# One product per head through device memory, two banks used in turn, and an earlier class stage

### What is the reference?

```python
pooled = x.reshape(Bb, Cc, n, K, n, K).sum(axis=(3, 5))
h = einsum('bcij,ce->bije', pooled, channel_weights)       # 196 tokens x 192
h = h + attn(layernorm(h))      # 12 heads of 16; relu of causal scores in place of softmax
h = h + ffn(layernorm(h))
# ffn: tokens 6..195: gelu(x @ fc1.T + b) @ fc2.T + b, hidden 768
#      tokens 0..5 (class tokens): a gate picks one of two routes, each
#      gelu(x @ atom_in.T + b) @ atom_out.T + b of two of five atoms
```

### What does the change do?

G is made once per image, two slots' worth of columns (`g_product` with b for the image): A is laid out with all heads side by side, without the repeated rows, so two matmuls of 196 columns make all 12 heads. ScalarE copies the bank to a high f16 part and VectorE takes the low part as the difference. Both are written to device memory (`write_g`, 8 transfers) and read back with heads along the columns and each part on as many partitions as the scores need (`read_g`, 4 transfers), into a `g_stack` of two images. The G bank is no longer G's alone: it and the bank `m_ps` are used in turn by G and the five other small products. Prefetch and pooling start 14 slots earlier, with a ring of 7 in place of 6, where the sums by ScalarE write their unused output over the pixels. In the setup the head matrices are made with four wide products (three matmuls each) in place of 24, and A from a masked block. In the class stage the gate's load, the gate's arithmetic, the transposes of the class tokens and the first atom's hidden products are moved into the slots of the last blocks, into other banks.

```diff
-RING = 6
+RING = 7
...
-S0_RING, S1_RING, H2_RING, GELU_RING = 10, 5, 3, 4
+S0_RING, S1_RING, H2_RING, GELU_RING = 10, 5, 4, 4
...
-HALVE, SUM = -38, -35
-U_SLOT, UT_SLOT, W_SLOT, VAR_SLOT, PN_SLOT, PT_SLOT = -19, -18, -16, -15, -14, -12
-H2_SLOTS, STAT2_SLOT = (26, 28), 32
-XHAT_SLOTS, XT_SLOTS = (32, 33), (37, 39)
+HALVE, SUM = -52, -49
+U_SLOT, UT_SLOT, W_SLOT, VAR_SLOT, PN_SLOT, PT_SLOT = -32, -32, -30, -29, -27, -24
+H2_SLOTS, STAT2_SLOT = (27, 28), 32
+XHAT_SLOTS, XT_SLOTS = (32, 33), (37, 40)
...
-FC2_SLOTS = (46, 48, 53, 56)
+FC2_SLOTS = (46, 48, 54, 56)
...
-G_LEAD = 3
-HEADS_SLOT, A_SLOT, WEIGHTS_SLOT = -30, -23, -14
+G_SLOT, G_OUT_SLOT, G_IN_SLOT = -17, -15, -9
+G_MEM = 4
+HEADS_SLOT, A_SLOT, WEIGHTS_SLOT = -44, -37, -28
...
+GATE_SLOTS = (792, 796, 802, 810, 813)
+NORM_SLOT, EXP_SLOT = 803, 811
+CT_SLOT, CH_SLOT, GATE_SLOT = 803, 811, 782
...
-M_BEFORE = dict(zip(M_ORDER[1:], M_ORDER))
+M_BEFORE = dict(zip(M_ORDER[2:], M_ORDER))
+M_BANK = {turn: i % 2 for i, turn in enumerate(M_ORDER)}
...
+        m_banks = [m_ps, g_ps]
...
-        g_hi = sb("g_hi", [128, 2, 2 * TOK], F16)
-        g_stack = sb("g_stack", [128, 3, 2 * TOK], F16)
+        g_parts = sb("g_parts", [128, 2, 2, 2 * TOK], F16)
+        g_stack = sb("g_stack", [128, 2, PAIRS * TOK], F16)
+        g_mem = nc.dram_tensor("g_mem", (G_MEM, 4, HD, PAIRS, TOK), F16).ap()
...
+            def write_g(b):
+
+                sp.wait_ge(g_split, b + 1)
+                wait(sp, g_in[b % 2], 16 * 4 * (b // 2 - G_MEM // 2 + 1))
+                for t in range(2):
+                    for j in range(2):
+                        dst = g_mem[b % G_MEM, 2 * j + t, :, :, :].rearrange("c p n -> p c n")
+                        sp.dma_start(dst[0:4], g_parts[64 * j:64 * j + 64, b % 2, t, 0:TOK]).then_inc(g_out[b % 2], 16)
+                        sp.dma_start(dst[4:6], g_parts[32 * j:32 * j + 32, b % 2, t, TOK:2 * TOK]).then_inc(g_out[b % 2], 16)
+
+            def read_g(b):
+
+                sp.wait_ge(g_out[b % 2], 16 * 8 * (b // 2 + 1))
+                wait(sp, k1_full, QUADS * (b - 1))
+                for i in range(4):
+                    src = g_mem[b % G_MEM, i, :, :, :].rearrange("c p n -> c (p n)")
+                    sp.dma_start(g_stack[32 * i:32 * i + 32, b % 2, :],
+                                 src.unsqueeze(0).broadcast_to([2, HD, PAIRS * TOK])).then_inc(g_in[b % 2], 16)
...
+                if s == GATE_SLOT:
+                    sp.wait_ge(h2_full, 2 * NBLK)
+                    sp.dma_start(gate_w, d["gate"].partition_broadcast(128).rearrange("p (n e) -> p n e", e=EMB)).then_inc(gate_in, 16)
...
-            def copy_g_hi(u):
-                act.wait_ge(g_full, u + 1)
-                wait(act, g_split, u - 1)
-                a.activation(g_hi[:, u % 2, :], g_ps[:, 0:2 * TOK], ACT.Copy).then_inc(g_hi_set, 1)
+            def copy_g_hi(b):
+                act.wait_ge(g_full, b + 1)
+                wait(act, g_out[b % 2], 16 * 8 * (b // 2))
+                a.activation(g_parts[:, b % 2, 0, :], turn_ps("g", b)[:, 0:2 * TOK], ACT.Copy).then_inc(g_hi_set, 1)
...
-                    ins = a.activation(unused[:, c, :], x_ring[:, n % RING, c * PIX:(c + 1) * PIX], ACT.Copy,
+                    pixels = x_ring[:, n % RING, c * PIX:(c + 1) * PIX]
+                    ins = a.activation(pixels, pixels, ACT.Copy,
...
-            for h in range(HEADS):
-                qb = (s_ps[1], 64 * h) if h < 8 else (k1_ps, 64 * (h - 8))
-                kb = (k1_ps, 256 + 64 * h) if h < 4 else (y_ps, 64 * (h - 4))
-                head_t(qb[0][0:HD, qb[1]:qb[1] + 64], h * HD)
-                head_t(kb[0][0:HD, kb[1]:kb[1] + 64], EMB + h * HD)
...
+            for o, rows in ((0, 128), (1, 64)):
+                head_columns(s_ps[1][0:rows, 64 * o:64 * o + 64], 128 * o, rows, 64)
+                head_columns(k1_ps[0:rows, 64 * o:64 * o + HD], EMB + 128 * o, rows, HD)
...
-            def g_product(u):
-                wait(pe, g_split, u)
-                if u == 0:
+            def g_product(b):
+                if b == 0:
                     pe.wait_ge(setup_v, A_DONE)
-                b = 2 * u // PAIRS
                 pe.wait_ge(p_stack_set, ((b + 1) * TOK - 1) // BT + 1)
                 c = b % IMGS * TOK
-                for j in range(2):
-                    pair = (2 * u + j) % PAIRS
-                    ins = mm(g_ps[:, j * TOK:(j + 1) * TOK], a_stack[:, pair * 128:(pair + 1) * 128], p_stack[:, 0, c:c + TOK])
+                for o in range(2):
+                    ins = mm(turn_ps("g", b)[:, o * TOK:(o + 1) * TOK], a_stack[:, o * 128:(o + 1) * 128], p_stack[:, 0, c:c + TOK])
                 ins.then_inc(g_full, 1)
...
-                return g_stack[:, s // 2 % 3, s % 2 * TOK + lo:s % 2 * TOK + hi]
+                return g_stack[:, s // PAIRS % 2, s % PAIRS * TOK + lo:s % PAIRS * TOK + hi]
...
-                pe.wait_ge(g_split, s // 2 + 1)
+                b = s // PAIRS
+                c = b % IMGS * TOK
+                pe.wait_ge(g_in[b % 2], 16 * 4 * (b // 2 + 1))
...
+                if s == CT_SLOT:
+                    class_columns()
+                if s == CH_SLOT:
+                    pe.wait_ge(ct_set, 1)
+                    pe.wait_ge(cls_w_in, 16 * 6)
+                    pe.wait_ge(relu1_set, SLOTS // 2)
+                    pe.wait_ge(g_split, NIMG)
+                    atom_hidden(0)
...
-                if g_at(s, G_LEAD) is not None:
-                    g_product(g_at(s, G_LEAD))
...
-            def split_g(u):
-                dve.wait_ge(g_hi_set, u + 1)
-                wait(dve, k1_full, u - 2)
-                v.scalar_tensor_tensor(g_stack[:, u % 3, :], g_hi[:, u % 2, :], neg_lo[:, 0:1],
-                                       g_ps[:, 0:2 * TOK], ALU.mult, ALU.add).then_inc(g_split, 1)
+            def split_g(b):
+                dve.wait_ge(g_hi_set, b + 1)
+                v.tensor_tensor(g_parts[:, b % 2, 1, :], turn_ps("g", b)[:, 0:2 * TOK], g_parts[:, b % 2, 0, :],
+                                ALU.subtract).then_inc(g_split, 1)
```

More of the change, by code:

```diff
@@ L121, in image_at, with a_column @@
     return b if r == 0 and 0 <= b < NIMG else None
-def g_at(s, lead):
-    u = (s + lead) // 2
-    return u if (s + lead) % 2 == 0 and 0 <= u < NU else None
+def a_column(h):
+    o, pair, j = h // 8, h // 2 % 4, h % 2
+    return 128 * o + (64 if o == 0 else 32) * j + HD * pair
 def ring_pieces(lo, hi):
@@ L304, in vit_tower_kernel @@
         b_out = sb("b_out", [128, NATOM, EMB], F32)
-        c_hid = [hid32[:, i * MT * 3 * 128:(i + 1) * MT * 3 * 128].rearrange("p (m n) -> p m n", m=MT) for i in range(2)]
+        c_hid = [hid32[:, i * MT * BT:i * MT * BT + MT * 3 * 128].rearrange("p (m n) -> p m n", m=MT) for i in (1, 0)]
         c_acc = o_tok[:, :, :].rearrange("p a n -> p (a n)")[:, 0:NCLS * EMB].rearrange("p (n e) -> p n e", n=NCLS)
@@ L439, in _ @@
             for s in range(FIRST_SLOT, LAST_SLOT):
-                n = half_at(s, SUM)
-                if n is not None and n + RING < NHALF:
-                    load_x(n + RING)
+                b = image_at(s, G_IN_SLOT)
+                if b is not None:
+                    read_g(b)
+                b = image_at(s, G_OUT_SLOT)
+                if b is not None:
+                    write_g(b)
+                for late in (0, 1):
+                    n = half_at(s - late, SUM)
+                    if n is not None and by_act(n) == late and n + RING < NHALF:
+                        load_x(n + RING)
                 if s == HEADS_SLOT:
@@ L458, in _ @@
                                      h2_tok[r:r + n, b % H2_RING, k * EMB:(k + 1) * EMB]).then_inc(cls_out, 16)
+                if s == GATE_SLOT:
+                    sp.wait_ge(h2_full, 2 * NBLK)
+                    sp.dma_start(gate_w, d["gate"].partition_broadcast(128).rearrange("p (n e) -> p n e", e=EMB)).then_inc(gate_in, 16)
+                if s == first_slot(NBLK - 1) + H2_SLOTS[1] + 3:
+                    sp.wait_ge(h2_full, 2 * NBLK)
+                    for i in range(MT // 2):
+                        rows = slice(HID // 2 + 128 * i, HID // 2 + 128 * i + 128)
+                        sp.dma_start(a_out_late[i], d["a_out_t"][rows, :]).then_inc(late_in, 16)
                 if s == first_slot(NBLK - 1) + SUM + 2 * HPB:
                     load_class_weights()
-            sp.wait_ge(h2_full, 2 * NBLK)
-            sp.dma_start(gate_w, d["gate"].partition_broadcast(128).rearrange("p (n e) -> p n e", e=EMB)).then_inc(cls_w_in, 16)
             for i in range(2):
@@ L603, in copy_v, with copy_columns, hidden_gelu @@
                 ins.then_inc(v_set, 1)
+            def copy_columns():
+                act.wait_ge(y_full, NIMG)
+                act.wait_ge(ct_full, 1)
+                for ps, c, k, n0, nn in CT_PARTS:
+                    ins = a.activation(cx_t[0:EH, k, n0:n0 + nn, :],
+                                       ps[0:EH, c:c + nn * 128].rearrange("p (n b) -> p n b", n=nn), ACT.Copy)
```

(147 more changed lines are left out.)

162 lines of the change are left out of this document (59 added, 103 removed).

### What did one profiled run look like?

How to read it: one execution, slowest core, us unless ns; L and a number is a source line. 1 busy time by engine, 2 the same in 40 slices (tenths; PEclk the granted TensorE clock), 3 DMA queues, 4 the chain that set the end, 5 groups by cost and what they waited for, 6 DMA issues and landing times.

```text
span 1512.1 us, 49035 instructions
## 1 busy us (share of the span) xinstructions
PE 1378.7 (91%) x17854; PEld 1050.2 (69%) x17854; DVE 1276.7 (84%) x2751; ACT 1152.0 (76%) x3152; POOL 1094.0 (72%) x1132
## 2 busy tenths in 40 slices
PE   7177999999999999999999999999999999999978
PEld 3145677777777777777777777777777777787667
DVE  2889998999989989989899999999999989887242
ACT  1257888878888888988888888888898888876531
POOL 3565978878778888787887977888788787753410
PEclk9988999999999999999999999999999999999999
DMA  7677776777777767777677777776777877660010
GB/s 257 266 291 258 240 259 226 250 250 247 250 242 258 267 231 248 251 258 267 229 245 249 254 256 239 236 268 235 249 251 245 273 232 245 241 189 19 23 53 16
DMA packets 89892, 342.70 MB, mean 227 GB/s; under 512 B 9897, under 2 KB 37559, under 8 KB 89336
## 3 DMA queue, kind: packets, MB, share of 16 engines
q1 hardware_dynamic: 89656, 339.56, 66.6%
HBM read 318.48 MB, written 19.86 MB: 224 GB/s over the span
## 4 chain that ended last, share of the span: by engine, by line
PE 52%; DVE 20%; issue 13%; ACT 12%; POOL 2%; DMA 1%; DVEq 0%; ACTq 0%; SPq 0%; POOLq 0%
PE f_ps L688 25%; PE y_ps L688 11%; PE s_ps L688 6%; DVE st L1032 5%; DVE g_stack L1026 4%; DVE pooled L1058 3%; PE g_ps L688 3%; ACT unused L581 2%; DVE st L1038 2%; PE k_ps L688 2%; ACT xhat L646 2%; PE m_ps L688 2%; ACT gelu L568 2%; ACT hid L569 2%; DVE y_t L1048 2%
## 5 line engine op out<-in xcount | busy, mean ns | idle before, releaser
L479 POOL TENSOR_TENSOR x_ring<-x_ring 128x768 f32<-128x768 f32 x294 | 533.4, 1820 | 41.1 <-DMA x_ring<-in_x 40.5
L1032 DVE SCALAR_TENSOR_TENSOR st<-s_ps,mask_k 128x392 f32<-128x392 f32 x768 | 424.8, 553 | 38.2 <-PE s_ps L688 37.5
L532 POOL TENSOR_TENSOR hid<-gelu,hid 128x512 f16<-128x512 f32 x294 | 339.3, 1162 | 42.4 <-ACT hid L569 42.3
L688 PE MATMUL f_ps<-w_hi,hid 128*128 128x192 f16 x2352 | 322.9, 246 | 0.7 <-issue 0.6
L688 PE MATMUL f_ps<-w_lo,hid 128*128 128x192 f16 x1176 | 289.2, 246 | 0.0
L560 ACT ACTIVATE g_hi<-g_ps 128x392 f16<-128x392 f32 x384 | 190.4, 496 | 116.1 <-PE g_ps L688 114.6
L1058 DVE TENSOR_REDUCE pooled<-x_ring 128x6 f32<-128x768 f32 x294 | 275.4, 939 | 2.9 <-POOL x_ring L479 2.8
L1026 DVE SCALAR_TENSOR_TENSOR g_stack<-g_hi,neg_lo,g_ps 128x392 f16<-128x392 f16 x384 | 234.5, 611 | 33.7 <-ACT g_hi L560 33.0
L688 PE MATMUL s_ps<-g_stack,p_stack 128*128 128x196 f16 x1536 | 254.0, 251 | 9.6 <-DVE st L1032 8.6
L581 ACT ACTIVATE unused<-x_ring 128x256 f16<-128x256 f32 x588 | 236.3, 409 | 3.7 <-DMA x_ring<-in_x 3.7
L688 PE MATMUL f_ps<-x_hi,w_hi 128*128 128x512 f16 x588 | 223.9, 381 | 4.5 <-ACT hid L569 4.1
(11 more groups left out here) (173 smaller groups left out, 2283.8 us busy)
## 6 DMA issues: line engine op xcount, KB each, us to landing
x_ring<-in_x SPq DMA_DIRECT2D x392, 768.0 KB, 5.8
out<-o_tok SPq DMA_DIRECT2D x49, 384.0 KB, 7.3
x_ring<-in_a_in_t SPq DMA_DIRECT2D x2, 1440.0 KB, 12.1
cx<-xhat SPq DMA_DIRECT2D x124, 4.5 KB
ch<-h_tok SPq DMA_DIRECT2D x124, 4.5 KB
a_out_early<-in_a_out_t SPq DMA_DIRECT2D x1, 1440.0 KB, 18.4
a_out_late<-in_a_out_t SPq DMA_DIRECT2D x1, 1440.0 KB, 20.2
y_t<-in_gate SPq DMA_DIRECT2D x1, 1152.0 KB, 6.1
```

Of the source, the lines that this page charges most:

```text
L479: p.tensor_tensor(w[:, :, 0:PIX // 2], w[:, :, 0:PIX // 2], w[:, :, PIX // 2:PIX], ALU.add).then_inc(x_halved, 1)
L532: p.tensor_tensor(hid[:, b % 2, 1, m, :], gelu32[:, n % GELU_RING, :], hid[:, b % 2, 0, m, :], ALU.subtract).then_inc(hid_set, 1)
L688: return nc.tensor.matmul(o, lhs_t, rhs, start=start, stop=stop)
L1032: v.scalar_tensor_tensor(st0[:, s % S0_RING, :], s_ps[s % 2][:, 0:2 * TOK], 0.0, mask_k0[:, :], ALU.max, ALU.mult).then_inc(relu0_set, 1)
```

### How fast was the old version?

| what | value |
|---|---|
| time, median of 3 | 1515.09 us (1514.32 to 1515.47) |
| the profiled execution's own time | 1513.93 us |
| its span | 1512.1 us |
| TensorE matmul busy | 1378.7 us (91%) |
| VectorE busy | 1276.7 us (84%) |
| ScalarE busy | 1152.0 us (76%) |
| GpSimd busy | 1094.0 us (72%) |
| main DMA queue | 89,656 packets, 339.56 MB, 66.6% of 16 engines' span |
| granted TensorE clock, mean | 0.99 of full |

### What was expected?

TensorE was taken to set the pace, with DMA bounding the gain. From 1515 us, 44 (TensorE work), 45 (idle time and bubbles) and 9 (class stage) were subtracted, giving 1417 us, between 1372 and 1466.

### Did it help?

The kernel now needs 45.9% more time.

The changed kernel takes 2212.32 us (2208.36 to 2212.73) against 1515.24 us, a ratio of 1.4593 with a 95% interval of 1.4572 to 1.4614: slower, where 1417 us had been forecast. Its profiled execution has a span of 2206.2 us.

What follows compares the result with a forecast made beforehand.

Steps and rivals of the forecast that it cites:

- the DMA as the next limit: Round trip of G: 0.45 MB more per image, 1.35 us at 335 GB/s atop 7.7 us, so 9.05 us per image.
- The rival that was named: Writes of G: each 392-byte row holds a DMA engine 100 ns, 11.0 us per image, kernel near 1600 us; slower had 0.06.
- the work taken off TensorE, ScalarE and VectorE: Products of G: 512 matmuls fewer, about 44 us of TensorE; fewer evictions and splits free about 127 us ScalarE, 156 us VectorE.
- the 9.6 us of the prediction: Time per image that goes with the forecast sum, just above the 9.05 us of DMA per image.
- its own work: TensorE's matmuls for the products: two per image in place of six, 512 fewer in all, worth about 44 us.
- its idle time: TensorE in the steady stretch: idle 5%, 66 us over 1316 us; 45 us of idle time and bubbles was to go.
- The front: Start of the kernel: 14 more slots of prefetch against four wide head products replacing 24 small ones, put equal, at 0.
- The class stage: End of the kernel: 6.10 us gate-transfer wait and about a quarter of 12.29 us of hidden products go, 9 us.

### Why was the prediction wrong?

The prediction saw the DMA as the next limit, but took the new transfers at the rate of the whole: 0.45 MB per image at 335 GB/s, 1.35 us on top of 7.7 us, 9.05 us per image. That is the step that failed. It holds only if the bytes spread over all 16 DMA engines as the image loads do. Here they did not: the writes' access patterns have 4 or 2 steps outermost and the reads' a repeat of 2, and each transfer ran on so many engines and no more. So two engines carried 16 rows of every transfer beside their share of the images. By an estimate from the packets' mean times that is 128 rows of 392 bytes at 28.9 ns, 64 of 2352 at 97 ns and 24.5 of 6144 at 234 (the median) to 282 ns, about 16 us per image. An image took 15.77 us in place of 10.32 us, while the mean share of the DMA engines stood at 0.56, and for 30% of the time exactly two packets were in progress.

**The main cause, shown:** with nothing changed but the order of the dimensions, so that 16 or more is outermost (the same 12 transfers, rows and bytes), the kernel took 1750 us in place of 2212 us: 462 of the 697 us lost came back, and exactly two packets were in progress for 2% of the time. With only the writes put in that order it took 1951 us, with 22%. The packets count the engines: the kernel with the order changed has exactly 160 packets of 4 bytes per image more than the one it was made from, as 12 x 16 is 160 more than the sum of 4 or 2 over the 12 transfers, 32. The Trainium skill states this rule in "DMA: Bandwidth & Descriptors", section "Why a DMA increments its semaphore by 16 and not by 1": the number of engines is the largest up to 16 that divides the slowest dimension longer than 1 of both access patterns, and each engine used posts its own increment. The traces agree: between the changed kernel and five variants of it, which the rule puts at 32, 192, 136, 26, 144 and 80 increments per image, the packets differ by just the amounts that the rule gives.

**The second cause, which the prediction did not price at all:** the one queue that issues all transfers. With only the order of the dimensions changed, an issue of the round trip took 0.64 us on average (the median is 0.59 us), and one of a class token's rows about 0.68 us, so the queue spent 727 of 800 us issuing and an image took 12.21 us. The prediction had no term for it, though the kernel before already put three image loads per image on that queue and the diff adds twelve transfers. Merging the four reads into one as well took that kernel from 1750 to 1567 us; with four writes in one piece and one read, five transfers in all, it took 1421 us. In the changed kernel itself this limit was hidden: there the same merging left 2210 us, because the queue was held up by the full engines, and each remaining write took longer to issue (1.29 us on average in place of 1.04 us). Neither the number of issues nor the latency of the round trip is therefore the main cause.

**The rival that was named had the right side and the wrong reason.** It feared that each 392-byte row would hold an engine for 100 ns and that the kernel would end near 1600 us. The rows took 28.9 ns, and it too spread them over all 16 engines. It also got 0.06 of the chances, and the range ended at 1466 us: a new route through device memory, for which the profile before has not one row, deserved more than that.

**What held:** the work taken off TensorE, ScalarE and VectorE, and the pace that follows from it. With 5 transfers on all engines an image takes 9.62 us, against the 9.6 us of the prediction, and the kernel 1421.1 us against its sum of 1417 us; the DMA share there is 0.93 of 9.62 us, 8.9 us, against 9.05 us. How well the total fits is in part luck. By TensorE's busy time from 400 to 800 us (386.82 us in place of 379.96) its own work fell by 64 us over all images and its idle time by 26 us, where 44 and 45 us had been forecast: the sum, 90 us, is as forecast, the two terms are not (a matmul's recorded 0.25 us is longer than the 0.085 us that one takes in a row of them, so the split is rough). The front was put at 0 and moved by 1.7 us in that run (first scores at 72.8 in place of 74.5 us). The class stage was put at 9 us and is worth 3 to 5 us: from the last scores to the end 118.2 us before, 113.6 us in the changed kernel and 115.1 us in the run with 5 transfers. In the changed kernel the work moved forward lengthened the last blocks, among which it went, by 11 us.

What stays open: how the last 146 us, from 9 spread transfers per image (1567 us) to 5 (1421 us), divide between fewer issues and writes that lie in one piece. All the variants made the scores from rows of G in another order, with the same amount of work; a kernel that also lays out its channels in that order was not made, so the 1421 us are not shown for a kernel that does the whole work as meant.

### What carries over to other kernels?

Price a new transfer three times: its bytes over all engines, its rows on the engines that it can really use, which is decided by the outermost dimension of its access pattern on both sides, and its issue on the queue, which is one after another for all transfers of that queue. A mean DMA share of half, 0.56 here, is no sign of room: look at how many packets are in progress at once, and count the packets. Where issues take about twice their shortest time, as the writes did here (1.04 us on average, 0.54 us at least), ask what holds the queue up from behind: fewer transfers did not help here until that was undone.

### What did the runs show of the hardware?

A leading repeat or a small count outermost confined a transfer to 2 or 4 of 16 DMA engines: with 16 outermost, the same 12 transfers had exactly 160 packets of 4 bytes per image more. While those engines were behind, a write took 1.04 us on average to issue, and 0.64 us once the transfers were spread; a read took 0.62 and 0.64 us. The rows of the queue, from the kernel after (tile g_mem; ns min/median/max):

```profile
L454 SPq DMA_DIRECT2D g_mem<-g_parts x512: 535/678/3129, 56.4 to 2069.7; - x171
L455 SPq DMA_DIRECT2D g_mem<-g_parts x512: 580/1047/3680, 57.1 to 2070.3; - x171
L463 SPq DMA_DIRECT2D g_stack<-g_mem x512: 575/592/8140, 66.2 to 2077.2; - x171
```

The least times hardly depend on the size: 535 ns for 64 rows of 392 bytes, 580 ns for 32 such rows, 575 ns for 32 rows of 2352 bytes. A page of the Trainium skill ("DMA: Bandwidth & Descriptors", section "Issuing engines are not separate DMA queues") calls the time to initiate a DMA usually small beside the DMA itself; here it was not. In the kernel with 12 spread transfers the larger writes put 4 rows of 27 ns on each engine, by estimate 0.11 us of packets beside 0.64 us to issue, and with 17.4 issues per image the issues were 11.1 of the 12.21 us of an image. TensorE's granted clock in the steady stretch of the kernel after was 0.83 of full, a mean over stretches at 2.4 GHz and at 1.2 GHz; between 430 and 690 us each stretch at 1.2 GHz followed a wait of TensorE of 2 to 9 us. It was 1.00 before and in the run with 5 transfers.
